# Two context tiles in turn, loaded one turn sooner, and new instruction orders for the first and last turns of a decoder layer

## The edit

`cin` becomes two tiles that take turns, each with its own semaphore. The step `b_ln` of group g now loads the rows of group g + 1, and that of group 0 loads groups 0 and 1. The wait is still for `b_xT` of group g - 1, which frees the tile that is loaded. HEAD and TAIL have new orders on all five engines; the repeating table ORDERS is as before. Every step is still done once for each group. In HEAD, SyncE's first `b_ln`, with the expert weights behind it, moves ahead of `a_ln.0.1` and `a_s.0.0`. In TAIL the places of `c_cb`, `b_write` and `b_ln` on SyncE change, and `b_ln.0.15`, which has nothing to load now, stands near the end.

```diff
@@ HEAD
 "sync": """
-        a_ln.0.0 a_ln.0.1 b_ln.0.0 a_s.0.0 b_ln.0.1 a_s.0.1 a_ln.0.2 a_ln.0.3 b_write.0.0 b_write.1.0
-        a_ln.0.4 a_s.0.2 b_ln.0.2 b_back.0.0 b_back.1.0 a_s.0.3 b_write.0.1 b_write.1.1 b_back.0.1
-        b_back.1.1 c_cb.0.0 c_cb.1.0 c_cb.2.0 c_cb.3.0 c_cb.4.0 b_ln.0.3 b_ln.0.4 b_write.0.2 c_cb.0.1
-        b_write.1.2 b_back.0.2 c_cb.1.1 b_back.1.2 c_cb.2.1 a_s.0.4 c_cb.3.1 c_cb.4.1 c_out.0.0 b_write.0.3""",
+        b_ln.0.0 a_ln.0.0 a_ln.0.1 a_s.0.0 a_s.0.1 a_ln.0.2 a_ln.0.3 b_write.0.0 b_write.1.0 b_ln.0.1
+        b_ln.0.2 b_back.0.0 b_back.1.0 a_s.0.2 b_write.0.1 b_back.0.1 b_write.1.1 b_back.1.1 b_ln.0.3
+        a_s.0.3 a_ln.0.4 c_cb.0.0 c_cb.1.0 c_cb.2.0 c_cb.3.0 c_cb.4.0 b_ln.0.4 b_write.0.2 b_write.1.2
+        a_s.0.4 b_back.0.2 b_back.1.2 c_cb.0.1 c_cb.1.1 c_cb.2.1 c_cb.3.1 c_cb.4.1 c_out.0.0 b_write.0.3""",
...
@@ TAIL
 "sync": """
-        a_ln.0.12 a_ln.0.13 b_write.1.10 a_s.0.12 b_back.0.10 c_cb.0.9 b_ln.0.12 b_back.1.10 c_cb.1.9
-        a_ln.0.14 c_cb.2.9 b_write.0.11 a_s.0.13 c_out.0.8 c_cb.3.9 b_write.1.11 c_cb.4.9 b_back.0.11
-        b_ln.0.13 b_back.1.11 c_cb.0.10 c_cb.1.10 c_cb.2.10 c_out.0.9 c_cb.3.10 a_s.0.14 b_write.0.12
-        b_write.1.12 b_back.0.12 b_back.1.12 c_cb.4.10 b_ln.0.14 c_cb.0.11 c_cb.1.11 c_cb.2.11 c_cb.3.11
-        c_cb.4.11 a_s.0.15 b_write.0.13 b_write.1.13 c_cb.0.12 b_back.0.13 b_back.1.13 c_out.0.10 c_out.0.11
-        c_cb.1.12 c_cb.2.12 c_cb.3.12 c_cb.4.12 b_ln.0.15 b_write.0.14 b_write.1.14 b_back.0.14 b_back.1.14
-        c_cb.0.13 c_cb.1.13 c_cb.2.13 a_ln.0.15 c_cb.3.13 c_cb.4.13 b_write.0.15 b_write.1.15 b_back.0.15
-        c_out.0.12 b_back.1.15 c_cb.0.14 c_cb.1.14 c_cb.2.14 c_cb.3.14 c_cb.4.14 c_out.0.13 c_cb.0.15
-        c_cb.1.15 c_cb.2.15 c_cb.3.15 c_cb.4.15 c_out.0.14 c_out.0.15""",
+        a_ln.0.12 b_ln.0.12 b_write.1.10 a_ln.0.13 a_s.0.12 b_back.0.10 b_back.1.10 c_cb.0.9 c_cb.1.9
+        a_ln.0.14 c_cb.2.9 c_cb.3.9 a_s.0.13 c_cb.4.9 c_cb.0.10 b_write.0.11 b_write.1.11 b_back.0.11
+        b_back.1.11 c_out.0.8 c_cb.1.10 c_cb.2.10 c_cb.3.10 c_out.0.9 b_write.0.12 b_write.1.12 c_cb.4.10
+        c_cb.0.11 b_back.0.12 b_back.1.12 a_s.0.14 c_cb.1.11 b_ln.0.13 c_out.0.10 c_cb.2.11 c_cb.3.11
+        c_cb.4.11 b_write.0.13 a_s.0.15 b_back.0.13 b_write.1.13 c_cb.0.12 b_back.1.13 b_ln.0.14 c_cb.1.12
+        c_cb.2.12 a_ln.0.15 c_cb.3.12 c_cb.4.12 b_write.0.14 b_write.1.14 b_back.0.14 b_back.1.14 c_out.0.11
+        c_cb.0.13 c_cb.1.13 c_cb.2.13 c_cb.3.13 c_cb.4.13 b_write.0.15 b_write.1.15 c_out.0.12 b_back.0.15
+        b_back.1.15 c_cb.0.14 c_cb.1.14 c_cb.2.14 c_out.0.13 c_cb.3.14 c_cb.4.14 c_cb.0.15 c_cb.1.15
+        c_cb.2.15 c_cb.3.15 c_cb.4.15 c_out.0.14 b_ln.0.15 c_out.0.15""",
 "tensor": """
...
-        a_qk.1.12 c_lg.0.9 a_qk.2.12 a_qk.3.12 a_qk.4.12 c_gu.3.8 a_qk.5.12 a_qk.6.12 c_gu.4.8 a_qk.7.12
-        b_t.2.10 b_t.3.10 c_dn.0.8 c_dn.1.8 c_dn.2.8 c_gu.5.8 b_pv.0.10 a_s.0.12 c_ct.0.9 b_xT.0.11 c_dn.3.8
-        c_dn.4.8 c_dn.5.8 c_gu.6.8 c_gu.7.8 c_gu.8.8 c_gu.9.8 c_gu.10.8 a_s.1.12 c_dn.6.8 c_dn.7.8 a_v.0.12
-        a_t.0.12 b_qk.0.11 c_dn.8.8 a_v.1.12 a_v.2.12 a_v.3.12 a_t.1.12 c_gu.11.8 c_gu.12.8 b_zt.0.10
...
-        c_lg.0.13 c_dn.0.12 b_t.2.14 b_t.3.14 c_dn.1.12 c_dn.2.12 c_gu.3.12 c_gu.4.12 c_gu.5.12 b_xT.0.15
-        b_pv.0.14 c_gu.6.12 c_gu.7.12 c_dn.3.12 c_dn.4.12 c_gu.8.12 b_qk.0.15 c_gu.9.12 c_dn.5.12 c_dn.6.12
-        c_dn.7.12 c_gu.10.12 c_gu.11.12 c_dn.8.12 c_gu.12.12 b_zt.0.14 c_dn.9.12 c_ct.0.13 b_s.0.15
...
+        c_lg.0.9 b_t.2.10 b_t.3.10 a_qk.1.12 a_qk.2.12 a_qk.3.12 a_qk.4.12 a_qk.5.12 a_qk.6.12 c_dn.0.8
+        c_gu.3.8 a_qk.7.12 c_gu.4.8 c_gu.5.8 c_dn.1.8 c_dn.2.8 b_pv.0.10 a_s.0.12 c_dn.3.8 c_dn.4.8 c_ct.0.9
+        c_gu.6.8 c_gu.7.8 c_gu.8.8 c_gu.9.8 c_dn.5.8 c_dn.6.8 b_xT.0.11 a_v.0.12 c_gu.10.8 b_qk.0.11
+        c_dn.7.8 a_s.1.12 a_t.0.12 a_v.1.12 a_v.2.12 a_t.1.12 c_dn.8.8 a_v.3.12 c_gu.11.8 b_zt.0.10 c_dn.9.8
...
+        c_dn.0.12 c_lg.0.13 b_t.2.14 c_gu.3.12 c_gu.4.12 c_gu.5.12 b_xT.0.15 b_t.3.14 c_dn.1.12 c_dn.2.12
+        c_gu.6.12 b_pv.0.14 b_qk.0.15 c_dn.3.12 c_dn.4.12 c_dn.5.12 c_gu.7.12 c_gu.8.12 c_gu.9.12 c_dn.6.12
+        c_gu.10.12 c_gu.11.12 c_dn.7.12 c_dn.8.12 c_dn.9.12 c_gu.12.12 b_s.0.15 c_ct.0.13 b_zt.0.14
...
@@ -350,7 +349,7 @@
         mxA = [sb("mxA0", [P, HU]), sb("mxA1", [P, HU])]
         smA, rA = sb("smA", [P, HU]), sb("rA", [P, NU, HU])
 
-        cin = sb("cin", [P, NPAIR, E])
+        cin = [sb(f"cin{k}", [P, NPAIR, E]) for k in range(2)]
         xh2, X1b = sb("xh2", [P, NPAIR, E]), sb("X1b", [P, NPAIR, E])
         X2 = [sb(f"X2_{k}", [P, NPAIR, E]) for k in range(3)]
         xcT = sb("xcT", [P, 2, TG])
@@ -388,7 +387,7 @@
 
         s_ident = sem("s_ident"); s_bqk = sem("s_bqk"); s_wv = sem("s_wv"); dve_wv = sem("dve_wv")
         s_wqk = [sem("s_wqk0"), sem("s_wqk1")]; s_w = sem("s_w"); s_mask = sem("s_mask"); s_wp = sem("s_wp"); s_w13 = sem("s_w13"); s_wrest = sem("s_wrest")
-        s_xin = [sem("s_xin0"), sem("s_xin1")]; s_xres = sem("s_xres"); s_ctx = sem("s_ctx"); s_out = sem("s_out")
+        s_xin = [sem("s_xin0"), sem("s_xin1")]; s_xres = sem("s_xres"); s_ctx = [sem("s_ctx0"), sem("s_ctx1")]; s_out = sem("s_out")
         act_w = sem("act_w"); dve_w = sem("dve_w"); pool_w = sem("pool_w")
         dve_mask = sem("dve_mask"); dve_bias = sem("dve_bias"); pool_bvp = sem("pool_bvp"); dve_wsum = sem("dve_wsum")
         act_w13 = sem("act_w13"); dve_w13 = sem("dve_w13")
@@ -503,9 +502,13 @@
                     sp.dma_start(xin[(g + 1) % 2][:], x_g[g + 1]).then_inc(s_xin[(g + 1) % 2], 16)
 
             def b_ln(n, g):
-                if due(g):
-                    sp.wait_ge(pe_bxT, g)
-                sp.dma_start(cin[:], ctx_g[g]).then_inc(s_ctx, 16)
+
+                if g == 0:
+                    sp.dma_start(cin[0][:], ctx_g[0]).then_inc(s_ctx[0], 16)
+                if g + 1 < GROUPS:
+                    if due(g):
+                        sp.wait_ge(pe_bxT, g)
+                    sp.dma_start(cin[(g + 1) % 2][:], ctx_g[g + 1]).then_inc(s_ctx[(g + 1) % 2], 16)
 
             def a_s(u, g):
                 if u == 0:
@@ -665,13 +668,13 @@
 
             def b_xT(n, g):
                 pe.wait_ge(ln_xh[1], g + 1)
-                pe.wait_ge(s_ctx, 16 * (g + 1))
+                pe.wait_ge(s_ctx[g % 2], 16 * (g // 2 + 1))
                 wait_banks(pe, g, [], [("b_xT", 0)])
                 o = bank_of("b_xT", 0)
                 for t in range(NPAIR):
                     tr(o[:, t * P:(t + 1) * P], xh2[:, t, :], ident[:])
                 for t in range(NPAIR):
-                    last = tr(o[:, TG + t * P:TG + (t + 1) * P], cin[:, t, :], ident[:])
+                    last = tr(o[:, TG + t * P:TG + (t + 1) * P], cin[g % 2][:, t, :], ident[:])
                 last.then_inc(pe_bxT, 1)
 
             def b_qk(n, g):
```

More of the change, by code:

```diff
@@ L84 @@
         a_qk.1.1 a_qk.2.1 a_qk.3.1 a_qk.4.1 a_qk.5.1 a_qk.6.1 a_pr.0.0 a_qk.7.1 a_v.0.1 a_s.0.1 b_xT.0.0
[L85 to L98, removed]
+        a_v.1.1 b_qk.0.0 a_s.1.1 a_t.0.1 a_t.1.1 a_v.2.1 a_v.3.1 a_pv.0.1 b_s.0.0 a_t.2.1 a_t.3.1 b_t.0.0
@@ new lines @@
+        a_pv.1.1 b_v.0.0 a_xT.0.2 b_t.1.0 a_pr.0.1 b_t.2.0 b_t.3.0 a_qk.0.2 a_qk.1.2 a_qk.2.2 a_qk.3.2
+        a_qk.4.2 a_qk.5.2 a_qk.6.2 a_qk.7.2 b_pv.0.0 a_s.0.2 b_xT.0.1 a_v.0.2 b_qk.0.1 a_v.1.2 a_v.2.2
+        a_s.1.2 a_t.0.2 a_t.1.2 a_v.3.2 a_pv.0.2 b_s.0.1 b_zt.0.0 b_zt.1.0 b_o.0.0 b_o.1.0 a_t.2.2 a_t.3.2
+        b_t.0.1 a_pv.1.2 b_t.1.1 a_xT.0.3 b_v.0.1 a_pr.0.2 a_qk.0.3 b_t.2.1 c_xT.0.0 a_qk.1.3 c_lg.0.0
+        a_qk.2.3 b_t.3.1 a_qk.3.3 a_qk.4.3 a_qk.5.3 a_qk.6.3 a_qk.7.3 b_pv.0.1 a_s.0.3 b_xT.0.2 a_v.0.3
@@ new lines @@
+        b_qk.0.2 a_v.1.3 a_v.2.3 a_s.1.3 a_t.0.3 a_t.1.3 b_zt.0.1 a_pv.0.3 b_s.0.2 c_ct.0.0 a_v.3.3 b_o.0.1
+        a_t.2.3 a_t.3.3 b_zt.1.1 a_pv.1.3 b_o.1.1 b_t.0.2 c_gu.0.0 c_gu.1.0 b_t.1.2 b_v.0.2 a_pr.0.3
+        a_xT.0.4 c_xT.0.1 c_gu.2.0 c_lg.0.1 a_qk.0.4 a_qk.1.4 a_qk.2.4 a_qk.3.4 a_qk.4.4 a_qk.5.4 a_qk.6.4
+        a_qk.7.4 c_gu.3.0 c_gu.4.0 c_gu.5.0 b_t.2.2 b_t.3.2 c_dn.0.0 c_dn.1.0 c_dn.2.0 b_pv.0.2 a_s.0.4
+        c_ct.0.1 b_xT.0.3 c_dn.3.0 a_v.0.4 c_dn.4.0 c_gu.6.0 c_gu.7.0 c_gu.8.0 b_qk.0.3 c_dn.5.0 a_v.1.4
@@ L99 @@
+        c_dn.6.0 a_s.1.4 a_t.0.4 a_t.1.4 c_dn.7.0 c_gu.9.0 c_gu.10.0 b_zt.0.2 c_gu.11.0 c_dn.8.0 c_gu.12.0
+        a_v.2.4 c_dn.9.0 c_dn.10.0 c_dn.11.0 a_pv.0.4 b_s.0.3 b_o.0.2 b_zt.1.2 a_v.3.4 c_dn.12.0 a_t.2.4
+        a_t.3.4 b_o.1.2 c_gu.0.1""",
     "scalar": """
         a_xT.0.0 a_qk.0.0 a_qk.1.0 a_qk.2.0 a_qk.3.0 a_qk.4.0 a_qk.5.0 a_qk.6.0 a_qk.7.0 a_s.0.0 a_v.0.0
-        a_s.1.0 a_s.2.0 a_v.1.0 a_v.2.0 a_t.0.0 a_t.1.0 a_s.3.0 a_zt.0.0 a_zt.1.0 a_v.3.0 a_t.2.0 a_t.3.0
+        a_s.1.0 a_v.1.0 a_s.2.0 a_v.2.0 a_t.0.0 a_t.1.0 a_s.3.0 a_zt.0.0 a_zt.1.0 a_v.3.0 a_t.2.0 a_t.3.0
@@ L107 @@
[L107 to L115, removed]
+        a_v.0.1 b_xT.0.0 a_s.0.1 a_s.1.1 b_qk.0.0 a_v.1.1 a_t.0.1 a_t.1.1 a_s.2.1 a_s.3.1 a_v.2.1 a_zt.0.1
```

(78 more changed lines are left out.)

184 lines of the change are left out of this document (74 added, 110 removed).

## The program it belongs to

```python
x = x + self_attn(_layernorm(x), Wq, bq, Wk, bk, Wv, bv, proj)      # 16 heads of 64, causal
x = x + cross_attn(_layernorm(x), ctx_1024, Wq, bq, Wk, bk, Wv, bv, Wo, bo)   # 16 heads of 8
x = x + moe(_layernorm(x), gate_w, gate_bias, w1, w2, w3, ws1, ws2, ws3)
# moe: 16 experts in 4 groups, the best 2 groups, then the best 4 experts, width 96, and one shared expert
```

## Where the time went without the edit

| what | value |
|---|---|
| median of 3 runs (lowest to highest) | 758.13 us (757.67 to 761.57) |
| the profiled execution: time, span | 757.59 us, 755.4 us |
| TensorE (PE) busy | 715.8 us, 95% |
| VectorE (DVE) busy | 604.0 us, 80% |
| ScalarE (ACT) busy | 442.9 us, 59% |
| GpSimd (POOL) busy | 299.9 us, 40% |
| mean granted TensorE clock | 0.988 |
| load of `cin`, issue to landing, median | 2.7 us |

### Profiler output for the unedited kernel

One profiled execution on the slowest core, in us unless ns is written; L12 is line 12 of the kernel. 1 busy time (PEld: TensorE's weight loads), 2 busy tenths in 40 slices (PEclk: granted clock), 3 DMA queues, 4 the chain that ended last, 5 costly groups with the idle time before them and its releaser, 6 DMA issues.

```text
span 755.4 us, 27397 instructions
## 1 busy us (share of the span) xinstructions
PE 715.8 (95%) x10980; PEld 657.4 (87%) x10980; DVE 604.0 (80%) x1738; ACT 442.9 (59%) x1078; POOL 299.9 (40%) x413
## 2 busy tenths in 40 slices
...
## 3 DMA queue, kind: packets, MB, share of 16 engines
...
## 4 chain that ended last, share of the span: by engine, by line
PE 69%; DVE 15%; issue 5%; POOL 4%; ACT 3%; DMA 1%; SPq 1%; POOLq 0%; DVEq 0%; ACTq 0%
PE PS L773 9%; PE PS L578 8%; PE PS L662 7%; PE PS L580 7%; PE PS L579 7%; PE PS L724 4%; PE PS L650 4%; PE PS L711 4%; PE PS L636 4%; POOL DA L1310 3%; DVE mxA L1029 2%; PE PS L627 2%; PE PS L702 2%; DVE HB L1182 2%; DVE HB L1184 2%
## 5 line engine op out<-in xcount | busy, mean ns | idle before, releaser
L1290 POOL TENSOR_TENSOR HB<-HB,CB 128x256 f32<-128x256 f32 x192 | 139.9, 732 | 239.1 <-DVE HB L1184 220.9
L950 ACT ACTIVATE HB<-PS 128x256 f32<-128x256 f32 (+1 forms) x208 | 79.0, 386 | 110.2 <-PE PS L773 71.9
L578 PE MATMUL PS<-x_hi,w_hi 128*128 128x256 f32 (+1 forms) x416 | 127.0, 305 | 0.1
L773 PE MATMUL PS<-w2s,HB 128*128 128x128 f32 (+1 forms) x832 | 121.0, 279 | 4.7 <-POOL HB L1290 4.3
L580 PE MATMUL PS<-x_lo,w_hi 128*128 128x256 f32 (+1 forms) x416 | 116.6, 280 | 0.0
L579 PE MATMUL PS<-x_hi,w_lo 128*128 128x256 f32 (+1 forms) x416 | 116.4, 280 | 0.0
L773 PEld LDWEIGHTS PS<-w2s,HB 128*128 128x128 f32 (+1 forms) x832 | 106.9, 191 | 10.2 <-POOL HB L1290 6.3
L1182 DVE SCALAR_TENSOR_TENSOR HB<-HB,PS 128x256 f32<-128x256 f32 (+1 forms) x208 | 85.4, 411 | 28.7 <-ACT HB L950 27.4
L1184 DVE SCALAR_TENSOR_TENSOR HB<-PS,HB 128x256 f32<-128x256 f32 (+1 forms) x208 | 88.2, 424 | 7.2
L1310 POOL TENSOR_TENSOR DA<-DA,rA 128x512 f32<-128x512 f32 x64 | 66.7, 1047 | 56.1 <-DVE rA L1052 55.0
L578 PEld LDWEIGHTS PS<-x_hi,w_hi 128*128 128x128 f32 (+1 forms) x416 | 78.1, 188 | 1.6 <-DVE DB L1033 0.4
(11 more groups left out here) (136 smaller groups left out, 1614.3 us busy)
## 6 DMA issues: line engine op xcount, KB each, us to landing
CB<-comb_dram SPq DMA_DIRECT2D x128, 96.0 KB, 2.7
CB<-comb_dram SPq DMA_DIRECT2D x128, 64.0 KB, 2.6
CB<-comb_dram SPq DMA_DIRECT2D x128, 32.0 KB, 2.4
...
```

The source lines that it names most:

```text
L578: mm(o, w_hi, x_hi, start=True, stop=False)
L773: last = mm(bank_of("c_dn", 0)[:, t * E:(t + 1) * E], HB[(NC * g + c) % 3][0:m, t * P:(t + 1) * P], w2s[0:m, c, :], start=(c == 0 and t == ...
L950: func(HB[(NC * g + c) % 3][0:m, :], bank_of("c_gu", c)[0:m, 0:TG], ACT.Tanh, scale=0.5)\
L1290: nc.gpsimd.tensor_tensor(HB[(NC * g + c) % 3][:], HB[(NC * g + c) % 3][:], CB[:, c, :], ALU.mult)\
```

## Forecast, written ahead of the run

The prediction took TensorE, busy for 715.8 of 755.4 us, to bound the kernel. Its sum was 758.1 - 3.9 (last context load) - 2.0 (wait for GpSimd) = 752.2 us, with a range of 746.5 to 757.5 us.

## On the chip

The kernel now needs 0.82% less time.

The changed kernel took 751.42 us (median of 6 runs, 749.29 to 754.32), the kernel before 757.89 us (median of 6 runs, 754.61 to 761.57). The ratio is 0.9918, with a 95% interval of 0.9889 to 0.9948: faster by 0.8%. The profiled execution of the changed kernel was its slowest run, 754.32 us with a span of 752.1 us, so its trace holds less of the gain than the median does.

The account below looks back on a forecast made before the run.

Parts of the forecast that it names:

- The middle turns give nothing: In a middle stretch of 160 us TensorE lacks only 1.7 us, so the earlier load finds next to nothing to win.
- The last context load: Last turns: loading one turn sooner removes a 2.67 us wait and 3.1 us of clock loss; 3.9 of 5.8 us count.
- VectorE, nearly as busy, keeps the last third: Last turns: VectorE is nearly as busy, so two thirds of the load's 5.8 us, 3.9 us, reach the end.
- The wait of 2.33 us for GpSimd: Down product at 549.17 us: the new tail order may dissolve the wait and clock loss; half of 4.0 us, 2.0 us.
- The first turns are neutral: First turns have their own waits and a lowered clock; their new order is taken as neutral, no gain or loss counted.
- The other side: Dense TensorE turns: two fresh waits, 2.5 us and 2.4 us clock loss each; VectorE swallows load's gain; 763 us, slower (0.11).

## Afterwards

### Why the prediction was right in size and direction, and which step was not

The main cause: in the kernel before, two transfers stood in SyncE's fixed list behind steps that waited for other engines or had many transfers to issue, and TensorE stood for each of them. The load of the last group's context rows was issued at 666.4 us although its tile had been free since 627 us: SyncE waited until 637.1 us for the attention output `zc`, then 6.3 us for the output rows `yo`, and issued 24 small transfers in 14.3 us. A quarter of group 9's per-token expert weights (tile `CB`) was issued at 542.5 us behind a step that had waited 13.7 us. With these two steps moved up in SyncE's list, one context tile and every computing order as before, the kernel took 749.35 us against 757.92 us, ratio 0.9905; the whole change gives 0.9918. The opposite half, the new computing orders with the old SyncE list, took 761.29 us against 756.44 us, ratio 1.0051. So the two transfers are enough for the whole gain, and no gain of the second tile or of the new computing orders beyond them is seen: the kernel with two tiles, the new last turns and the old first ones took 749.81 us, the same within the noise as the 749.35 us of one tile and two moved steps. A gain or loss of 1 to 2 us by any of these parts would not be seen.

Point by point:

- *The middle turns give nothing.* Right. TensorE is busy 158.30 of 160 us there against 158.32. With two tiles and all old orders the ratio was 0.9932, the same as with the last load alone moved, so the earlier load is seen to pay in that one turn only; a gain of up to 1.5 us elsewhere is not excluded.
- *The last context load: a wait of 2.67 us and 3.1 us of clock, 5.8 us, of which two thirds reach the end, 3.9 us.* Right, and close. With that load alone moved in SyncE's list, one tile as before, the write of group 15's `zc` came 5.4 us earlier and the last output 4.1 us earlier in the trace (here and below each trace's lag at a mark at 436 us, ahead of the last turns, is taken off); by medians it was 4.9 us, and the interval of its ratio, 0.9903 to 0.9962, spans 2.9 to 7.4 us.
- *VectorE, nearly as busy, keeps the last third.* A part is given back, but the traces show the clock beside VectorE. With both transfers moved, the lead shrank from 9.1 us at group 15's `zc` to 7.7 us at the end, and the granted clock was 0.88 and 0.78 in the two stretches of 5 us from 715 to 725 us, which by itself is worth 0.34 x 5 = 1.7 us of TensorE's work. Before `zc` it had fallen once more, to 0.69 at 685 to 690 us. In the kernel before it was 1.00 all the way from 680 to 740 us, although TensorE's waits there are the same, up to 1.8 us for GpSimd and 2.2 us for VectorE. The two other kernels with old computing orders and the last load early show the same two falls (0.66 and 0.70 with the load moved, 0.66 and 0.67 with two tiles). Why the same waits cost clock there and not in the kernel before stays open, and how much of the loss is VectorE's own, no run separated.
- *The wait of 2.33 us for GpSimd with 1.65 us of clock behind it: half of 4.0 us, as the new order may or may not dissolve it.* Taken by itself, this term was sized too small, by a half. Moving the per-token expert weights ahead of the waiting step dissolved all of it: ScalarE's cast of group 14's rows, at 568 us, came 4.0 us earlier, and against the kernel with the load alone moved the end came another 3.6 us earlier in the trace (7.65 - 4.09) and 3.65 us by medians (753.0 - 749.35). In the changed kernel the same cast came only 2.1 us earlier; its computing orders differ there, so what the term brought inside the whole change is not separated. The prediction looked at TensorE's order and at GpSimd, and not one step further back: GpSimd itself had waited 5.21 us for `CB`, and SyncE's list showed why. Read that far, there was reason to count the whole term, as the new list has that transfer ahead of the step that waits.
- *The first turns are neutral, as the expert weights go ahead of two small loads.* In the trace the large expert weights go ahead of one more transfer, the input rows `xin`; the rows `xres` stood behind them in the old list too. No gain of the new first turns was seen: with the old first turns and the new last ones the kernel took 749.81 us, ratio 0.9901. A cost of 1 to 2 us is not excluded.
- *The other side, new waits that the new orders open.* It did not happen in the changed kernel, but the mechanism is real. With SyncE's list left old, TensorE's new order was ready for the last context rows 1.7 us earlier, the load was issued 1.3 us later (both against the kernel before, with the lag at 436 us taken off), and the wait was 5.71 us instead of 2.67 us; the kernel took 761.29 us. The time given for this way, 763 us, does not follow from its terms: two waits of 2.5 us with 2.4 us of clock loss each are 9.8 us, which gives 767.9 us, or 763 us if only half of it reaches the end, and that half was not stated.

The sum came out at 752.2 us against a measured 751.42 us. That it came this close is in part luck. By medians the two transfers are worth 8.6 us (757.92 - 749.35) where the sum had 5.9 us, and the changed kernel kept 6.5 us (757.89 - 751.42). Whether it really keeps less is not shown, as the intervals of the two ratios overlap. In its profiled run, the slowest of six, a part is lost in a stretch at a clock of 0.83 from 710 to 720 us, worth 0.17 x 10 = 1.7 us of TensorE's work. With the same last turns and the old first ones the clock in that stretch was 1.00, and the lead at the end was 7.9 us instead of 5.7 us. One trace of each cannot tell whether the first turns or chance made this difference.

Why a waiting step blocks its followers is told in the Trainium skill, "Perfetto Trace Analysis", section "DMA Instruction — HWDGE (DVE, Sync)": the semaphore wait of such a transfer is done by the issuing sequencer, and not by the DMA engines. The trace agrees: SyncE waited 17.7 us for `zc` and 6.3 us for `yo`, and nothing of its list went out meanwhile. The Trainium skill, "TensorE: Matmul & The Clock Gate", section "HAM oscillation — how this bites in real kernels", describes that a wait for a transfer can put TensorE back to the halved clock, so that the work behind it starts slow; the stretch after the wait of 2.67 us agrees, with 0.50 for 5 us. Not every wait of this kernel did so, as the last section shows.
